# Columns of the listed edges by max_index on VectorE, one look-up in place of two, squares on GpSimd, new orders

**Profiler page.** One profiled execution on the slowest core, in us unless ns is written; L12 is line 12 of the kernel. 1 busy time (PEld: TensorE's weight loads), 2 busy tenths in 40 slices (PEclk: granted clock), 3 DMA queues, 4 the chain that ended last, 5 costly groups with the idle time before them and its releaser, 6 DMA issues.

```text
span 73.2 us, 1482 instructions; the slowest of 8 cores (71.1 to 73.2 us)
## 1 busy us (share of the span) xinstructions
PE 63.6 (87%) x455; PEld 50.5 (69%) x455; DVE 50.6 (69%) x234; ACT 51.6 (71%) x111; POOL 15.0 (20%) x34
## 2 busy tenths in 40 slices
PE   3999899999999999999999999999999999861000
PEld 1333466959995999995999778687999988640000
DVE  4005999899999967996910991218985968999900
ACT  2903598999999798968994999799902687642400
POOL 5800000007500000002899700000000262220000
PEclk9999999999999999999999999999999999999755
DMA  0579700000000000000000000000000000000350
GB/s 0 69 208 325 265 12 0 4 0 0 0 0 9 0 4 0 0 0 0 9 0 0 0 0 0 0 9 0 4 0 0 0 0 9 0 0 13 131 158 7
DMA packets 2379, 2.26 MB, mean 31 GB/s; under 512 B 192, under 2 KB 1984, under 8 KB 2368
## 3 DMA queue, kind: packets, MB, share of 16 engines
q1 hardware_dynamic: 2096, 2.00, 9.5%
q10 hardware_dynamic: 272, 0.13, 0.6%
HBM read 1.61 MB, written 0.52 MB: 29 GB/s over the span
## 4 chain that ended last, share of the span: by engine, by line
PE 75%; DMA 7%; DVE 7%; ACT 3%; issue 1%; DVEq 0%
PE pW L465 16%; PE pY L491 14%; PE pX L459 9%; DMA rows<-adjT 7%; PE pY L474 3%; PE pM L271 3%; PE pY L397 3%; PE pM L428 3%; PE pE L428 3%; PE pE L438 2%; PE pM L438 2%; PE pY L406 2%; PE pE L341 2%; DVE R L304 2%; DVE OUT L321 2%; PE pM L255 1%
## 5 line engine op out<-in xcount | busy, mean ns | idle before, releaser
L465 PEld LDWEIGHTS pW<-weights_now,H 128*128 128x128 f32 x96 | 11.6, 192 | 2.2 <-issue 1.7
L491 PE MATMUL pY<-hot,Z 128*128 128x128 f32 x96 | 12.8, 278 | 0.0
L465 PE MATMUL pW<-weights_now,H 128*128 128x128 f32 x96 | 12.8, 280 | 0.0
L491 PEld LDWEIGHTS pY<-hot,Z 128*128 128x128 f32 x96 | 11.6, 192 | 0.8 <-issue 0.8
L657 ACT ACTIVATE H<-EX,halfc 128x512 f32<-128x512 f32 x12 | 8.7, 722 | 0.8 <-PE pW L465 0.4
L930 DVE TENSOR_SCALAR hot<-rows,ranks,squareD 128x128 f32<-128x128 f32 x32 | 9.1, 352 | 0.0
L654 ACT ACTIVATE EX<-pX,weights_now 128x512 f32<-128x512 f32 x12 | 8.2, 680 | 0.8 <-PE pX L459 0.8
L496 PE MATMUL pW<-idle 128*128 128x512 bf16 x19 | 7.6, 568 | 1.2 <-DVE idle L978 1.2
L1144 POOL TENSOR_TENSOR RFB<-RF,all_biases 128x512 f32<-128x512 f32 x2 | 2.6, 1325 | 28.2 <-ACT RF L665 28.2
L330 POOL TENSOR_TENSOR X1B<-X,all_biases 128x128 f32<-128x128 f32 (+2 forms) x4 | 2.9, 726 | 20.8 <-DVE X L321 20.8
L459 PE MATMUL pX<-G,weights_now 64*128 64x512 f32 x24 | 6.8, 641 | 0.0
(11 more groups left out here) (168 smaller groups left out, 131.1 us busy)
## 6 DMA issues: line engine op xcount, KB each, us to landing
XT<-x_features SPq DMA_DIRECT2D x2, 256.0 KB, 6.0
rows<-adjT SPq DMA_DIRECT2D x1, 256.0 KB, 5.7
out_nodes<-OUT SPq DMA_DIRECT2D x1, 256.0 KB, 2.1
weights_after<-late_weights SPq DMA_DIRECT2D x1, 224.0 KB, 6.1
weights_now<-early_weights SPq DMA_DIRECT2D x1, 194.0 KB, 5.5
rows<-adjT ACTq DMA_DIRECT2D x1, 128.0 KB, 4.1
rows<-adjT SPq DMA_DIRECT2D x1, 128.0 KB, 5.4
all_biases<-biases SPq DMA_DIRECT2D x1, 128.0 KB, 6.0
```

The costliest lines, as they stand in the source:

```text
L465: last = eng.matmul(pW[i][:, bass.ts(p, P)], H[i][:, bass.ts(p, P)], W2T, start=True, stop=True)
L491: last = eng.matmul(sums(g), Z[i][u % BUFFERS][:, p, :], hot[u % BUFFERS][:, SLOTS * i + p, :], start=(u, i, p) in BEGINS, stop=False, ski ...
```

**Old kernel.**

| What | Before |
|---|---|
| time, median of 3 runs | 75.23 us (74.99 to 76.87) |
| time of the profiled execution | 75.03 us |
| span of its slowest core | 73.2 us |
| PE busy | 63.6 us (87%), 455 matmuls |
| PEld busy | 50.5 us (69%) |
| DVE busy | 50.6 us (69%), 234 instructions |
| ACT busy | 51.6 us (71%), 111 instructions |
| POOL busy | 15.0 us (20%), 34 instructions |
| chain that ended last | PE 75%, DMA 7%, DVE 7%, ACT 3% |

**Reference program.**

```python
def _L0_gnn_ref(r, e, A, W1, b1, W2, b2, Wa, Wd1, bd1, Wd2, bd2):
    g = jnp.exp(coeff * diff * diff)                 # 64 Gaussians of each edge's distance
    h = ssp(jnp.einsum('bijg,fg->bijf', g, W1) + b1)
    Wf = jnp.einsum('bijf,gf->bijg', h, W2) + b2
    rf = jnp.einsum('bjd,fd->bjf', r, Wa)
    Wf = Wf * Am
    y = jnp.einsum('bjf,bijf->bif', rf, Wf * Am)
    y = ssp(jnp.einsum('bif,df->bid', y, Wd1) + bd1)
    return jnp.einsum('bid,ed->bie', y, Wd2) + bd2
...
x = _layernorm(x + _L0_gnn_ref(x, adj, adj, ...))
x = _layernorm(x + _L1_gnn_ref(x, adj, weight, bias))  # degree-normalised adjacency
```

**Modification.** VectorE finds, with 8 `max_index` for each group, the column of each ranked value, and writes the columns beside the values into `rows`. That buffer now holds the features RF (128), 12 values, 12 columns and the place, so one product fetches all of them, and `list_rf` with its copies on ScalarE is gone. The one-hot matrices of the list compare a constant row of numbers with the column, where they compared the fetched adjacency row with the value. `left` is made by `match_replace`. The squares of the adjacency matrix move from ScalarE to GpSimd. The orders of all engines are new.

```diff
-ROW = P + MORE + 1
+FIELDS = 2
+ROW = P + FIELDS * MORE + 1
...
-            return PART * i + p % PART, edgeL[h][:, i, p:p + 1], squareL[h][:, i, p:p + 1], listed[h][:, i, p, 0:P]
+            return PART * i + p % PART, nodeL[h][:, i, p:p + 1], squareL[h][:, i, p:p + 1], iota[:, 0:P]
...
-            def list_rf(h, i):
-
-                eng.wait_ge(act_look[h], LOOKS - 1 + i)
-                eng.wait_ge(act_rf, h + 1)
-                for p in range(SLOTS):
-                    q, l = PART * i + p % PART, p // PART
-                    last = eng.matmul(list_bank(i)[:, bass.ts(p, P)], pick[h][:, q, bass.ts(l, P)], RF[h][:, q, :],
-                                      start=True, stop=True)
-                last.then_inc(pe_lrf[h], 1)
...
             keep_clock(WARM)
+            keep_clock(2)
             turn("direct", 0)
...
-            keep_clock(2)
             lin1(0)
             project(0)
             turn("direct", 1)
-            degrees(1)
+            lin2(0, 1)
             starts(0)
             spread(2)
-            lin2(0, 1)
             lin1(1)
             lin2(0, 0)
+            degrees(1)
+            project(1)
             look_up(0, 0)
             look_up(0, 1)
-            project(1)
+            lin2(1, 0)
             look_up(0, 2)
             look_up(0, 3)
-            lin2(1, 0)
-            list_rf(0, 0)
             lin1(2)
             lin2(1, 1)
-            list_rf(0, 1)
+            messages(0, 0)
+            messages(0, 1)
             turn("list", 0)
-            messages(0, 0)
+            messages(1, 0)
             bd_product()
-            messages(0, 1)
             spread(3)
             starts(1)
-            messages(1, 0)
+            lin2(2, 0)
             lin2(2, 1)
-            lin2(2, 0)
+            lin1(3)
+            messages(1, 1)
             look_up(1, 0)
             look_up(1, 1)
-            messages(1, 1)
             look_up(1, 2)
             look_up(1, 3)
-            lin1(3)
+            lin2(3, 1)
             shared(0)
...
-            def copy_list_rf(h, i):
-                eng.wait_ge(pe_lrf[h], i + 1)
-                eng.activation(LRF[h][:, i, :, :], list_bank(i)[:, :].rearrange("p (a b) -> p a b", b=P), ACT.Copy)\
-                   .then_inc(act_lrf[h], 1)
...
-            def adj_squared(h):
-                eng.wait_ge(s_A[h], 16 * (2 - h))
-                eng.activation(A2[h][:, :, :], A[h], ACT.Square).then_inc(act_sq, 1)
...
-                        last = eng.scalar_tensor_tensor(left[h][:, q, :], A[h][:, q, :], ranks[h][:, q, TOP - 1:TOP],
-                                                        A[h][:, q, :], ALU.is_lt, ALU.mult)
+                        last = eng.match_replace(left[h][:, q, :], ranks[h][:, q, 0:TOP], A[h][:, q, :], 0.0)
...
+                if stage == "nodes":
+                    eng.wait_ge(dve_list[h], at(LIST_DVE, 0, "more"))
+                    for q in range(GRAPHS):
+                        eng.max_index(nodes[h][:, q, 0:TOP], ranks[h][:, q, 0:TOP], A[h][:, q, :])
+                        last = eng.max_index(nodes[h][:, q, TOP:RANKS], ranks[h][:, q, TOP:RANKS], left[h][:, q, :])
+                    last.then_inc(dve_list[h], 1)
+                if stage == "numbers":
+                    eng.wait_ge(dve_list[h], at(LIST_DVE, 0, "nodes"))
+                    eng.tensor_copy(rows[h][:, :, P + MORE:P + 2 * MORE], nodes[h][:, :, DIRECT:RANKS]).then_inc(dve_list[h], 1)
...
-                    eng.tensor_tensor(match[h][:, :, :], match[h][:, :, :],
-                                      listed[h].rearrange("p i s r -> p (i s) r")[:, :, P:P + MORE], ALU.mult)\
+                    eng.tensor_tensor(matched[h][:, :, :, :], match[h][:, :, :].unsqueeze(2).broadcast_to([P, PAIRS * SLOTS, FIELDS, MORE]),
+                                      listed[h].rearrange("p i s r -> p (i s) r")[:, :, P:P + FIELDS * MORE]
+                                      .rearrange("p s (f m) -> p s f m", f=FIELDS), ALU.mult)\
                        .then_inc(dve_place[h], 1)
                 if stage == "listed":
                     eng.wait_ge(dve_place[h], at(PLACE_DVE, 0, "value"))
-                    eng.reduce_sum(edgeL[h].rearrange("p i s -> p (i s)"), match[h][:, :, :], AX.X).then_inc(dve_place[h], 1)
+                    eng.reduce_sum(found_in[h].rearrange("p i s f -> p (i s f)"), matched[h][:, :, :, :].rearrange("p s f m -> p (s f) m"), AX.X).then_inc(dve_place[h], 1)
...
-                    eng.wait_ge(act_lrf[h], i + 1)
-                    rf = LRF[h][:, i, :, :]
+                    rf = listed[h][:, i, :, 0:P]
...
             direct(0, "top")
+            lane(0, "left")
             direct(0, "hi")
             direct(0, "mid")
             direct(0, "lo")
-            lane(0, "left")
             lane(0, "more")
+            lane(0, "nodes")
+            direct(1, "top")
+            lane(0, "numbers")
+            direct(1, "hi")
             lane(0, "found")
+            direct(1, "mid")
             direct(0, "square")
-            direct(1, "top")
-            direct(1, "hi")
-            direct(1, "mid")
             direct(1, "lo")
             lane(0, "count")
+            hots(0, 0)
             lane(1, "left")
             picks(0, "base")
+            hots(1, 0)
             direct(1, "square")
-            hots(0, 0)
             picks(0, "pick")
             lane(1, "more")
-            degree()
             message(0, 1)
             message(0, 0)
-            hots(1, 0)
+            degree()
+            lane(1, "nodes")
+            message(1, 0)
             hots(0, 1)
             listed_edges(0, "place")
+            lane(1, "numbers")
             listed_edges(0, "match")
+            lane(1, "found")
             listed_edges(0, "value")
             listed_edges(0, "listed")
-            message(1, 0)
             listed_edges(0, "hi")
-            lane(1, "found")
             listed_edges(0, "mid")
             listed_edges(0, "lo")
-            bias_columns()
             hots(1, 1)
-            message(1, 1)
-            hots(2, 1)
             lane(1, "count")
             second_bias()
+            message(1, 1)
+            bias_columns()
             picks(1, "base")
             judge()
+            hots(2, 0)
             picks(1, "pick")
...
+            def adj_squared(h):
+                eng.wait_ge(s_A[h], 16 * (2 - h))
+                eng.tensor_tensor(A2[h][:, :, :], A[h], A[h], ALU.mult).then_inc(pool_sq, 1)
```

More of the change, by code:

```diff
@@ L55 @@
 DIRECT_DVE = ["top", "hi", "mid", "rest", "lo", "differ", "power", "square"]
-LIST_DVE = ["left", "more", "differ", "found", "lane", "count", "half", "reach", "base", "middle", "end", "pick"]
+LIST_DVE = ["left", "more", "nodes", "numbers", "differ", "found", "lane", "count", "half", "reach", "base", "middle", "end", "pick"]
 PLACE_DVE = ["place", "match", "value", "listed", "hi", "mid", "rest", "lo", "square"]
@@ L119, in gnn_kernel @@
         choose = sb("choose", [P, PAIR * SLOTS * HALVES, NG], bf16)
+        adj = both(sb, "adj", [P, GRAPHS, P])
+        A = [adj[h][:, :, :] for h in (0, 1)]
         rows = both(sb, "rows", [P, GRAPHS, ROW])
-        A = [rows[h][:, :, 0:P] for h in (0, 1)]
+        RF = [rows[h][:, :, 0:P] for h in (0, 1)]
         XT, XS = both(sb, "XT", [P, GRAPHS, P]), both(sb, "XS", [P, GRAPHS, P])
-        A2, AI, AIS, RF = both(sb, "A2", [P, GRAPHS, P]), both(sb, "AI", [P, GRAPHS, P]), both(sb, "AIS", [P, GRAPHS, P]), both(sb, "RF", [P, GRAPHS, P])
+        A2, AI, AIS = both(sb, "A2", [P, GRAPHS, P]), both(sb, "AI", [P, GRAPHS, P]), both(sb, "AIS", [P, GRAPHS, P])
         RFB = both(sb, "RFB", [P, GRAPHS, P])
@@ L146, in gnn_kernel @@
         place, match = both(sb, "place", [P, PAIRS, SLOTS]), both(sb, "match", [P, PAIRS * SLOTS, MORE])
-        edgeL, squareL = both(sb, "edgeL", [P, PAIRS, SLOTS]), both(sb, "squareL", [P, PAIRS, SLOTS])
+        nodes = both(lambda *a: sb(*a, mybir.dt.uint32), "nodes", [P, GRAPHS, RANKS])
+        matched = both(sb, "matched", [P, PAIRS * SLOTS, FIELDS, MORE])
+        found_in = both(sb, "found_in", [P, PAIRS, SLOTS, FIELDS])
+        edgeL, nodeL = ([found_in[h][:, :, :, f] for h in (0, 1)] for f in range(FIELDS))
+        squareL = both(sb, "squareL", [P, PAIRS, SLOTS])
         restL = both(sb, "restL", [P, PAIRS, SLOTS])
-        LRF = both(sb, "LRF", [P, PAIRS, SLOTS, P])
         DIFF2, G = both(sb, "DIFF2", [P, W]), both(sb, "G", [P, W])
@@ L188, in gnn_kernel @@
         pe_look, act_look = both(sem, "looked_up"), both(sem, "listed_copied")
-        pe_lrf, act_lrf = both(sem, "list_rf_done"), both(sem, "list_rf_copied")
-        act_sq, pool_rfb, pool_eye, pool_ai = sem("squares_done"), sem("rfb_done"), sem("adj_eye_done"), sem("adj_scaled")
+        pool_sq, pool_rfb, pool_eye, pool_ai = sem("squares_done"), sem("rfb_done"), sem("adj_eye_done"), sem("adj_scaled")
         pe_degree, dve_degree, pool_degree = sem("degree_pe"), sem("degree_dve"), sem("degree_pool")
```

(148 more changed lines are left out.)

16 lines of the change are left out of this document (5 added, 11 removed).

**Forecast.** The prediction took TensorE to bound the middle of the kernel. Net gain 3.2 - 1.1 + 0.4 (two warm-ups less) = 2.5 us; then 75.2 - 2.5 + 1.0 (pick) - 0.2 (tails) = 73.5 us, range 71.9 to 75.5 us.

**After the run.** Run time went down by 0.58%.

The changed kernel takes 74.78 us (median of 20 runs, 74.04 to 76.02), the kernel before 75.12 us (median of 20 runs beside them). The ratio is 0.9942, with a 95% interval of 0.9915 to 0.9968: some 0.4 us faster, where 1.7 us were forecast (75.2 to 73.5 us). In some runs the cores of one die show a lower clock and take longer: the medians in us hold these slow runs, the ratios and their intervals leave them out, so where the two disagree the ratio is the one to read. The profiled execution took 74.96 us, and the span of its slowest core is 73.2 us, as before.

What follows compares the result with a forecast made beforehand.

Steps and rivals of the forecast that it cites:

- 3.56 us less 0.3 us for wider rows: TensorE, middle of the kernel: four feature look-ups of 0.89 us removed, eight remaining take 153 columns for 141; leaves 3.2 us.
- The condition: TensorE, 20 to 30 us: a product removed there comes off the end, as long as its successors' operands are ready.
- The searches: VectorE: eight max_index per group at 0.25 to 0.3 us, 2.2 us a group, about 2.4 us with the column copy.
- group 1's pick: VectorE, before group 1's look-up: ends near 34 us, TensorE there near 32 us; wait 0 to 2.5 us, likeliest 1 us.
- 1.1 us for moving `left` ahead of them: Group 0's left, 1.13 us on VectorE, stands ahead of the first turn's splits, so TensorE's start slips by that.
- 0.2 us back from their new order: Tails at the kernel's end: a few tenths back from their new order, booked as 0.2 us.
- the case of no gain: Searches cost 0.4 us each, the wait on pick becomes some 4 us, time 76.8 us; slower by over 2% had 0.10.
- not on the chain: ScalarE loses four copies and two squares, which the prediction said were not on the chain.

**Why the prediction was wrong.**

**The main cause.** The time fell by 0.4 us and not by 1.7 us because TensorE was not the only engine without slack. The kernel before, with its second look-up (the 16 feature products and their copies) taken out and nothing added, does 3.56 us less on TensorE and gains only 1.1 us (74.04 us, ratio 0.985). With 2.1 us of one-hot matrices taken off VectorE as well it gains 2.4 us (72.77 us, ratio 0.968), while the same relief alone, on the kernel before, gains nothing (ratio 0.9985, interval 0.9948 to 1.0023). So VectorE's queue was the second limit, hidden right behind the first. The change put its price on that second limit: the searches for the columns, 2.1 us for each group, take back 0.8 us (the changed kernel with all of them left out takes 73.99 us, ratio 0.984). The new order adds to it: its tails take at least 0.34 us longer than the old ones (10.95 to 11.37 us where every core took 10.61 or 10.62 us).

**The step that failed.** The prediction said that a product taken off TensorE comes off the end as long as its successors' operands are ready, saw a TensorE busy for 10.00 of 10.00 us, and booked 3.56 us less 0.3 us for wider rows. The sizes were right: TensorE's busy time fell by 3.4 us, and a pair of look-up products with 153 columns took 0.53 us where a pair with 141 took 0.48 us. The condition was what it did not test. A full TensorE says that its operands come in time for the present pace, and not that they would come any earlier. From 8 to 20 us VectorE had been busy for 11.48 of 12 us too, and from 20 to 30 us for 8.60 of 10. In the old kernel with the products taken out TensorE stood waiting 0.78 us for VectorE in one place.

**The searches.** They were put at 0.25 to 0.3 us each and measured 0.26 us. The Trainium skill, "Vector Engine (DVE) Microarchitecture Reference", section 3.9 on the match and index hardware, says that the positions of the eight largest values are found by a separate pass of a value load and a find. The trace agrees: each search is a MATCH_VALUE_LOAD (0.07 us) and a FIND_INDEX8 (0.28 us), which overlap a little. But they were charged in the wrong place. The prediction feared group 1's pick, ending near 34 us, with a wait of about 1 us. That pick ended at 31.90 us, 0.8 us before TensorE came to it, and leaving out group 1's searches moved no stage up to the last summing product of the units. What costs is group 0's searches, which stand near the head of VectorE's queue; with them left out that product ended 0.93 us earlier.

**The order of left and splits.** `left` is the matrix without its eight largest values, and the splits prepare TensorE's first turn. The prediction charged 1.1 us for moving `left` ahead of them, and the first turn did come 1.04 us later. But with `left` put back behind them the first turn came 0.7 us earlier, the first look-up at the same time (13.7 against 13.6 us), and the ratio to the kernel before was 0.9986 (0.9925 to 1.0046), so no gain. A start that comes earlier is worth nothing when the next operand comes from the same late queue.

**The tails.** The prediction booked 0.2 us back from their new order. They took at least 0.34 us longer: TensorE waits 0.81 and 0.86 us for VectorE's X there, where it waited 0.37 us twice for ScalarE. On cores where the granted clock fell from 1.00 to 0.50 before the last products the tails took up to 11.37 us. Part of it can be work moved, as two steps of one tail now stand behind the last message. No run has the old tails alone in the new kernel, so the size of this term is read from the traces and not shown by a run.

**Luck in the number.** Two costs that the prediction feared did not come, 1.1 us for `left` and 1.0 us for the pick. Without them its sum would have been 71.4 us, and further off. Its sum for the case of no gain is also a little off: with a wait of 4 us in place of 1 us its terms give 76.5 and not 76.8 us.

**ScalarE.** It was passed over as not on the chain. It lost copies and squares, and its busy time fell by 2.7 us, but its queue carries VectorE's delay on: distances wait for the middle of the spans, and behind them stand the features, a soft and the squares of the next unit, for which TensorE waited 0.35 and 0.16 us. In the emptied old kernel TensorE also waited 0.51 us for a soft. That is less a full queue than a way there and back: the soft works on a product that TensorE had just made, and the products taken out had filled the time. No run took work off ScalarE alone.

**The page and the rule.** The Trainium skill, "Perfetto Trace Analysis", section on identifying the most-contended engine, says to find the engine with the highest occupancy and to optimise it first, and to judge TensorE's headroom by how much of its peak it uses and by the busy share of its weight loads. The weight loads were busy for 50.5 us, as much as VectorE with 50.6 and ScalarE with 51.6 us. By these shares no engine stood out, and that fits what the two cuts showed for TensorE and VectorE.

**What stays open.** 1.1 us gained less 0.8 us paid is 0.3 us, near the 0.4 us measured, but part of that is luck: the 1.1 us come from the old order, with the old tails and the old first turn. The changed kernel without searches reaches 0.984, the old one with its second look-up left out and VectorE relieved 0.968. The traces place that difference in the first turn, 1.04 us later, and in the tails, 0.34 us longer; so `left` ahead of the splits seems to cost its 1 us once the searches are gone, but no run shows it. Of the 3.56 us, some 1.2 us did not come off even with VectorE relieved; the one large gap that is left is the 0.51 us behind the soft. Not tried alone were the one-hot matrices ahead of group 0's spans, the squares on GpSimd, and the adjacency matrix in a buffer of its own, which landed 0.4 us earlier in the one profiled execution.

**What to carry to other kernels.**

An engine that shows no gap is the limit at the present pace, and its share says nothing of how far behind the second one is. Before you book work taken off it, look at the other engines' busy time in the same stretches: here VectorE was at 11.48 of 12 us and 8.60 of 10 us, and 3.56 us became 1.1 us. The share does not rank them either, since ScalarE was at 9.12 of that 10 us. Work that is moved to such an engine costs by where it stands: 2.1 us of searches near the head of the queue delayed the end of the units by 0.9 us, and another 2.1 us further back by nothing. Test for a second limit by two cuts, each alone and both together: here they gave 1.1 us, 0.1 us (within the noise) and 2.4 us. And use the cores as runs of their own: where the end follows the start of TensorE, TensorE sets the pace, and where it stays put, another engine does.

**What was not expected of the hardware.**

A search for eight values in 128 columns (MATCH_VALUE_LOAD and FIND_INDEX8) came every 0.26 us, against 0.22 us for a MAX8 over the same row. Four match_replace took 1.13 us, as long as the four scalar_tensor_tensor that they replace (1.13 us). The squares of 128x512 elements took 1.04 us on GpSimd, against 0.63 us on ScalarE, and did not show in the chain.
